# Image 0's head: squares and variance by 128 tokens, later variances summed over channels by TensorE, weight diagonals on ScalarE, a new order on four engines

**Profile.** The page is one execution under the profiler, slowest core; times in us unless marked ns, Lnnn a source line. Parts: engine busy times, 40 slices in busy tenths (PEclk is TensorE's granted clock), DMA queues, the critical chain, the costliest instruction groups (busy, mean ns, idle before and its releaser), DMA issues.

```text
span 296.9 us, 3796 instructions; the slowest of 8 cores (294.7 to 296.9 us)
## 1 busy us (share of the span) xinstructions
PE 285.0 (96%) x1370; PEld 153.7 (52%) x1370; DVE 237.7 (80%) x323; ACT 188.3 (63%) x262; POOL 160.9 (54%) x89
## 2 busy tenths in 40 slices
PE   8998989999999999999999999999999999999990
PEld 8533334445637865444444456886444444444470
DVE  0699999837999888888769968899999999833571
ACT  1458887695877401366366577795999959655710
POOL 0296688999970912899873050044082509996000
PEclk9999999999999999999999999999999999999997
DMA  6936985797050659331600502700000000027036
GB/s 173 328 91 80 221 262 102 181 271 250 40 141 0 178 110 210 105 40 35 174 5 0 142 0 79 205 0 2 0 0 0 3 0 1 2 68 214 1 88 196
DMA packets 25539, 29.69 MB, mean 100 GB/s; under 512 B 18480, under 2 KB 18608, under 8 KB 24496
## 3 DMA queue, kind: packets, MB, share of 16 engines
q1 hardware_dynamic: 25520, 29.45, 39.1%
HBM read 21.05 MB, written 4.19 MB: 85 GB/s over the span
## 4 chain that ended last, share of the span: by engine, by line
PE 67%; DVE 15%; POOL 10%; ACT 3%; issue 3%; DVEq 0%; POOLq 0%; ACTq 0%
PE ring L116 18%; PE ring L118 18%; PE ring L117 18%; POOL tokens L597 3%; POOL pair_sum L520 3%; DVE w L1203 2%; POOL total L526 2%; PE ring L1654 1%; PE ring L1687 1%; POOL sum_lo L533 1%; DVE k_max L1157 1%; PE qv_bank L116 1%; PE norm_bank L116 1%; PE qv_bank L118 1%; PE qv_bank L117 1%
## 5 line engine op out<-in xcount | busy, mean ns | idle before, releaser
L1325 DVE SCALAR_TENSOR_TENSOR h_lo<-ring,mlp_scales,h_hi 128x512 f16<-128x512 f32 x28 | 20.8, 746 | 13.5 <-ACT h_hi L701 13.2
L904 ACT ACTIVATE ring<-ring,fc1b,mlp_scales 128x512 f32<-128x512 f32 x32 | 23.9, 746 | 10.5 <-PE ring L118 10.4
L1203 DVE SCALAR_TENSOR_TENSOR w<-fc_staged,interp_taps,w 128x512 f32<-128x512 f32 x24 | 28.6, 1191 | 0.5
L116 PE MATMUL ring<-gq,xt_hi 128*128 128x512 f16 x64 | 24.3, 379 | 1.9 <-DMA xt_lo<-xn_lo 1.3
L116 PE MATMUL ring<-ek_hi,mt 128*128 128x512 f32 x64 | 25.6, 400 | 0.0
L118 PE MATMUL ring<-ek_hi,mt 128*128 128x512 f32 x64 | 25.0, 390 | 0.0
L116 PE MATMUL ring<-xn_hi,wq_hi 128*128 128x512 f16 x64 | 24.3, 380 | 0.6 <-ACT e_tmp L784 0.6
L117 PE MATMUL ring<-ek_lo,mt 128*128 128x512 f32 x64 | 24.9, 390 | 0.0
L116 PE MATMUL ring<-ll_hi,w_hi 128*128 128x512 f16 x64 | 24.3, 379 | 0.1
L118 PE MATMUL ring<-ll_hi,w_lo 128*128 128x512 f16 x64 | 24.3, 379 | 0.0
L117 PE MATMUL ring<-gq,xt_hi 128*128 128x512 f16 x64 | 24.3, 379 | 0.0
(11 more groups left out here) (278 smaller groups left out, 795.9 us busy)
## 6 DMA issues: line engine op xcount, KB each, us to landing
fc_staged<-in_fc_rows SPq DMA_DIRECT2D x8, 1024.0 KB, 7.2
tokens<-in_x SPq DMA_DIRECT2D x2, 2048.0 KB, 15.8
out_dram<-tokens SPq DMA_DIRECT2D x8, 512.0 KB, 4.1
w<-in_fc_t SPq DMA_DIRECT2D x2, 1024.0 KB, 7.9
centred<-in_x SPq DMA_DIRECT2D x1, 1024.0 KB, 10.5
staged<-in_wqkv_t SPq DMA_DIRECT2D x1, 1024.0 KB, 12.4
staged_v<-in_wqkv_t SPq DMA_DIRECT2D x1, 1024.0 KB, 7.5
wp<-in_wproj_t SPq DMA_DIRECT2D x1, 1024.0 KB, 5.9
```

The costliest lines, as they stand in the source:

```text
L116: nc.tensor.matmul(out, a_hi, b_hi, start=start, stop=False, skip_group_check=skip)
L904: nc.scalar.activation(hbank[i % RING], hbank[i % RING], ACT.Gelu, bias=fc1b[:, g:g + 1], scale=w1_undo).then_inc(h_act.sem, 1)
L1203: stt(to, fc1_st[:, u % 2, i, :], coef[:, m, i:i + 1], to, ALU.mult, ALU.add).then_inc(tap, 1)
L1325: stt(lo, hbank[i % RING], h_by, hi, ALU.mult, ALU.subtract).then_inc(h_lo_r.sem, 1)
```

**Starting point.**

- time, median of 3 (lowest to highest): 298.81 us (298.56 to 299.05)
- profiled execution: its time / span of its slowest core: 298.68 / 296.9 us
- busy: TensorE, VectorE, ScalarE, GpSimd: 285.0, 237.7, 188.3, 160.9 us
- TensorE busy in 10-20, 20-30, 30-40, 40-50 us: 9.68, 8.69, 9.34, 9.71 us
- VectorE busy in the same: 8.10, 9.76, 9.72, 9.55 us
- granted TensorE clock in 0-250 us, share of full speed: 1.00

**Task.**

```python
def _ln_c(v, eps=1e-6):                     # over the 512 channels of each token
    m = jnp.mean(v, axis=1, keepdims=True)
    s = jnp.var(v, axis=1, keepdims=True)
    return (v - m) / jnp.sqrt(s + eps)

x = x + conv(_ln_c(x), w_qkv, w_proj, b_proj)     # x: (16, 512, 32, 32)
# conv: q, k, v = split(w_qkv @ x); k = softmax over the 1024 tokens, q = softmax over a head's 64
#       channels; out = (q v^T) k, projected by w_proj, plus b_proj
t = to_tokens(x)
t = t + ffn(_ln_t(t), ...)                        # Haar, fc1, gelu, fc2, inverse Haar
```

**Modification.** The first 256 tokens are squared and their variance summed in two steps of 128. The variances of tokens 256-511 and 512-1023 are summed over the four channel groups by TensorE in PSUM; GpSimd's additions of squares are gone. The query and key weights' diagonals are made by ScalarE instead of VectorE. The third inverse handles one 128-token block for its columns instead of two. Warm-up products go from 8 to 6. TensorE, VectorE, ScalarE and GpSimd get a new order in the head.

```diff
-WARM_UP, WARM_MEAN = 8, 2
+WARM_UP, WARM_MEAN = 6, 2
# GpSimd
-            def first_square_sum(c):
-                q, s, t = min(c, 2), within(c), quarter(c)
-                pool.wait_ge(n0.squared, c + 1)
-                add(pair0[q][:, :, s], squares0[q][:, 0:2, s], squares0[q][:, 2:4, s], ALU.add).then_inc(n0.sq_added, 1)
-                pool.wait_ge(n0.sq_added, 2 * c - 1)
-                add(total0[:, 1, t], pair0[q][:, 0, s], pair0[q][:, 1, s], ALU.add).then_inc(n0.sq_added, 1)
...
-            first_square_sum(1)
             first_low(0)
-            first_square_sum(2)
-            first_square_sum(3)
+            weight_low(Q_PART, (0,))
             first_low(1)
-            weight_low(Q_PART, (0,))
             weight_low(Q_PART, (1,))
# ScalarE
+            def weight_diagonal(part):
+                act.wait_ge(ident_in, 16)
+                if part:
+                    act.wait_ge(w_spread, part)
+                act.wait_ge(w_row_max[part], 1)
+                nc.scalar.activation(diag[:, :], ident[:, :], ACT.Identity, scale=scale(part, 0),
+                                     bias=tiny[:, 0:1]).then_inc(w_diag, 1)
             def first_square(c):
-                act.wait_ge(n0.centred, c + 2)
                 if c == 0:
-                    nc.scalar.activation(squares_chunks, first_chunks, ACT.Square).then_inc(n0.squared, 1)
+                    for t in range(2):
+                        act.wait_ge(n0.centred, t + 1)
+                        nc.scalar.activation(squares_chunks[:, t], first_chunks[:, t],
+                                             ACT.Square).then_inc(n0.squared, 1)
                 else:
+                    act.wait_ge(n0.centred, c + 2)
...
             first_square(0)
+            first_guess(0)
             query_bound()
-            first_guess(0)
             q_exps(0, 0)
+            weight_diagonal(Q_PART)
             first_square(1)
             first_high(0)
+            weight_high(Q_PART, (0,))
             q_high(0, 0)
             q_exps(0, 1)
             first_guess(1)
             first_square(2)
             first_square(3)
             q_high(0, 1)
-            weight_high(Q_PART, (0,))
             first_high(1)
+            first_guess(2)
             q_exps(0, 2)
-            first_guess(2)
-            q_exps(0, 3)
-            q_high(0, 2)
             weight_high(Q_PART, (1,))
             first_high(2)
+            q_high(0, 2)
+            first_high(3)
+            q_exps(0, 3)
             weight_bound(K_PART)
-            first_high(3)
+            weight_diagonal(K_PART)
             q_high(0, 3)
# VectorE
             def first_inverse(q):
...
-                picked = first_guess_row(q)[1][:, 0:FT].rearrange("p (k n) -> p k n", k=2)
+                n = min(RAW - 2 * q, 2)
+                picked = first_guess_row(q)[1][:, 0:n * P].rearrange("p (k n) -> p k n", k=n)
...
             query_max()
-            weight_diagonal(Q_PART)
             first_inverse(0)
             q_shift_chunk(0, 0)
-            weight_scale(Q_PART)
+            query_join()
             first_centre(1)
             first_scale(0)
+            weight_scale(Q_PART)
             q_normal(0, 0)
             q_shift_chunk(0, 1)
             q_low(0, 0)
...
             q_normal(0, 1)
             first_inverse(1)
             first_scale(1)
+            q_low(0, 1)
             q_shift_chunk(0, 2)
-            q_low(0, 1)
-            q_shift_chunk(0, 3)
-            q_normal(0, 2)
             first_inverse(2)
             first_scale(2)
+            q_normal(0, 2)
+            first_scale(3)
             q_low(0, 2)
-            first_scale(3)
+            q_shift_chunk(0, 3)
+            q_shift_chunk(0, 4)
             q_normal(0, 3)
-            weight_diagonal(K_PART)
-            q_shift_chunk(0, 4)
             q_low(0, 3)
# TensorE
             def first_variance(q):
-                if q == 0:
-                    pe.wait_ge(n0.squared, 1)
-                    all_channels(var0[0].rearrange("p (t n) -> p t n", n=P),
-                                 lambda j: squares_chunks[:, :, j, :]).then_inc(n0.var, 1)
-                else:
-                    pe.wait_ge(n0.sq_added, (2, 6)[q - 1])
-                    pe.wait_ge(n0.centred, (3, 5)[q - 1])
-                    nc.tensor.matmul(var0[q], ones32, total0[:, 1, PART[q]], start=True, stop=True).then_inc(n0.var, 1)
+                pe.wait_ge(n0.squared, (3, 5)[q - 1])
+                all_channels(var0[q], lambda j: squares0[q][:, j, :]).then_inc(n0.var, 1)
+
+            def first_variance_chunk(t):
+                pe.wait_ge(n0.squared, t + 1)
+                return all_channels(var0[0][:, t * P:t * P + P], lambda j: squares_chunks[:, t, j, :])
...
             keep_warm(WARM_MEAN)
-            raw_query(0, range(0, 2))
-            first_variance(0)
-            raw_query(0, range(2, J))
+            first_variance_chunk(0)
+            raw_query(0, range(0, 1))
+            first_variance_chunk(1).then_inc(n0.var, 1)
+            raw_query(0, range(1, J))
+            raw_query(1, range(0, 2))
+            first_mean(1)
+            raw_query(1, range(2, J))
             weight_spread(Q_PART)
-            first_mean(1)
-            raw_query(1, range(J))
             raw_query(2, range(J))
             first_mean(2)
             first_variance(1)
```

More of the change, by code:

```diff
@@ L178, in program @@
         eps_t = sb("eps_t", [P, 1])
+        tiny = sb("tiny", [P, 1])
         small = sb("weight_scales", [P, 3, 6])
@@ L517, in _ @@
             nc.gpsimd.memset(eps_t[:, :], LN_T_EPS).then_inc(consts, 1)
+            nc.gpsimd.memset(tiny[:, :], 1e-30).then_inc(consts, 1)
             def pair_rows(x, added):
@@ L697, in _ @@
             nc.scalar.preload_act_table_set("natural_log_exp_and_others")
-            act.wait_ge(consts, 3)
+            act.wait_ge(consts, 4)
             def copy(to, source, **more):
@@ L1066, in query_max, with query_join, value_diagonal @@
                                         apply_absolute_value=True).then_inc(w_half_max, 1)
+            def query_join():
                 dve.wait_ge(w_half_max, 2)
                 tt(scale(Q_PART, 0), scale(Q_PART, 0), scale(Q_PART, 5), ALU.max).then_inc(w_row_max[Q_PART], 1)
[L1070 to L1075, removed]
+            def value_diagonal():
+                dve.wait_ge(w_spread, V_PART)
+                dve.wait_ge(w_row_max[V_PART], 1)
+                nc.vector.tensor_scalar(diag[:, :], ident[:, :], scale(V_PART, 0), 1e-30, ALU.mult, ALU.add).then_inc(w_diag, 1)
             def weight_scale(part):
@@ L1122, in first_inverse @@
                 dve.wait_ge(n0.inv_dev, q + 1)
-                picked = first_guess_row(q)[1][:, 0:FT].rearrange("p (k n) -> p k n", k=2)
-                stt(picked, var0[q][:, 0:FT].rearrange("p (k n) -> p k n", k=2), -0.5,
-                    ident[:, :].unsqueeze(1).broadcast_to((P, 2, P)), ALU.mult, ALU.mult).then_inc(on_diagonal, 1)
+                n = min(RAW - 2 * q, 2)
+                picked = first_guess_row(q)[1][:, 0:n * P].rearrange("p (k n) -> p k n", k=n)
+                dve.wait_ge(ident_in, 16)
+                stt(picked, var0[q][:, 0:n * P].rearrange("p (k n) -> p k n", k=n), -0.5,
+                    ident[:, :].unsqueeze(1).broadcast_to((P, n, P)), ALU.mult, ALU.mult).then_inc(on_diagonal, 1)
                 dve.wait_ge(on_diagonal, q + 1)
-                nc.vector.reduce_sum(inv_col[:, rows(q)], picked, AX.X).then_inc(inv_col_r, 1)
+                nc.vector.reduce_sum(inv_col[:, 2 * q:2 * q + n], picked, AX.X).then_inc(inv_col_r, 1)
             def first_scale(c):
@@ L1133, in first_scale @@
                 if q:
-                    dve.wait_ge(n0.sq_added, 2 * c)
                     stt(squares0[q][:, :, within(c)], first[q][:, :, within(c)], -0.5 * X_SCALE,
@@ L1386, in _ @@
                 if t == 6:
-                    weight_diagonal(V_PART)
+                    value_diagonal()
                 q_shift_chunk(0, t)
```

**Forecast.** TensorE was taken to bound the kernel; the third Gram chunk and the rest starting 1.7 to 2 us later, less up to 0.5 us taken back by later waits, gave about +1.5 us: 300.3 us, range 298.6 to 301.8.

**After the run.** Change in run time: +1.2%.

| | before | after |
|---|---|---|
| time, median of 5 runs | 299.05 us | 302.73 us |
| ratio, 95% interval | | 1.0121 (1.0104 to 1.0138) |
| profiled execution: time / span of its slowest core | 298.68 / 296.9 us | 302.53 / 300.8 us |
| spans of the eight cores | 294.7 to 296.9 us | 296.9 to 300.8 us |
| TensorE busy, slowest core | 285.0 us | 289.7 us |

In some executions of most of these kernels one die or both ran at a mean granted clock of about 0.9 or less and took 20 us or more longer: the ratios and the times called comparable leave them out, two of the five of after among them. The three others took 302.31, 302.53 and 302.73 us. On the means of the comparable executions the kernel became 3.6 us slower (302.5 against 298.9 us); 1.5 us was forecast.

The account below looks back on a forecast made before the run.

Parts of the forecast that it names:

- TensorE bounds the kernel, so the time moves with the head: Whole kernel: TensorE busy 285.0 of 296.9 us; time follows when it has image 0's head behind it, around 41 us.
- About +1.3 and +2.6 us of variance work: TensorE's variances: tokens 256 to 511 about +1.3 us, tokens 512 to 1023 about +2.6 us, 8 passes each instead of 2.
- Two warm-up products fewer, -0.9 us: TensorE's start: 4 passes of 0.24 us fewer, -0.9 us, leaving +3.0 us of work.
- The wait for the transposed low half should vanish: TensorE's 1.3 us head wait goes: GpSimd loses about 6 us of square sums, normalized tokens come about 1.5 us earlier.
- Alone this leaves +1.1 us: TensorE's head: what remains of +3.0 us of work once the transposed low half's wait vanishes, put at +1.1 us.
- The second wait will grow, the low half comes at about 40 us: Third Gram chunk: query low half at about 40 instead of 37.9 us; chunk and rest start 1.7 to 2 us later.
- Later waits of TensorE may take back up to 0.5 us: TensorE behind the head: later waits may take back up to 0.5 us of the later start.
- The sum of +1.5 us: Whole kernel: later third Gram chunk, less what later waits take back, gives about +1.5 us, 300.3 us.

Follow-up runs that it names:

- control: Changed kernel, chunk 2's query steps put back, join behind the tokens 512 to 1023 load and an added reduction, GpSimd's addition waiting for the join: 299.55 us, ratio 1.0027.
- the forced kernel: Changed kernel, chunk 2's query steps put back, join behind that load and a reduction, so it meets GpSimd's addition: no comparable execution, all eight 325.25 to 325.76 us.

**Why the prediction was right in direction and missed the size.**

**Main cause.** The kernel became 3.6 us slower (ratio 1.0121; 302.5 us against 298.9) mostly through two losses that come with the new order of the work. First, on VectorE the third 128-token chunk's query low half, which TensorE needs for its third Gram chunk, stands behind the third inverse deviation and both scales, and these wait for a longer variance. So TensorE waits 2.1 us instead of 0.6 us for it on every core, and on some cores its granted clock then falls to half speed for about 3 us, 1.3 to 1.7 us more. Second, on some cores the join of the query row maximum (VectorE takes the larger of two numbers in each partition) meets a GpSimd addition and lasts 2.2 us instead of 0.15 us. With the join kept apart from that addition, and nothing else changed, the kernel took 300.8 and 301.2 us; with chunk 2's query steps alone put back ahead of the third inverse 298.2 to 300.9 us; with both, 299.1 us (one execution), and 299.55 us (seven executions, ratio to before 1.0027) with a small extra wait beside them. So about 3 of the 3.6 us go away with those two losses.

This doesn't make the longer variance sums on TensorE free. Put into the kernel before in its old order, they cost 1.7 us by themselves (300.51 us). In the new order with both losses removed (the kernel of the seven executions), chunk 5, the first of TensorE's work behind the third Gram chunk, starts as early as before (40.96 against 40.95 us, means of eight cores). The new order can hide the sums; as it was written it lost that again. About 0.8 us stays: TensorE's last product of the kernel ends at 290.5 us there against 289.75 us before, and 0.6 us of that is a wait for a query low half ahead of chunk 6.

**"TensorE bounds the kernel, so the time moves with the head": right.** TensorE's first product of chunk 5 came 1.85 us later on the mean of the six cores whose join took 0.15 us (42.8 against 40.95 us), and its last product of the kernel ended 2.0 us later (291.8 against 289.75 us). Nothing was won back.

**"About +1.3 and +2.6 us of variance work": right.** The rows after have 8 passes in 1.89 us and 8 in 3.60 us where 2 in 0.59 and 2 in 1.02 us stood. Of these 3.9 us of work, 1.7 us reach the time when the sums alone are put into the kernel before: its waits of 1.2 us for the transposed low half and of 0.6 us for the third chunk's low half are gone there, which is most of the difference.

**"Two warm-up products fewer, -0.9 us": mis-sized.** The warm-ups end 0.8 us earlier, but the means behind them need the loads of the first tokens: they end 0.26 us earlier on the slowest core, which waits 0.26 us for its load, and 0.5 us earlier on the mean of the eight cores (6.55 against 7.03 us).

**"The wait for the transposed low half should vanish": right, with one reading wrong.** It is on no core of after. But of the 6 us of square sums only 2.0 us (1.27 and 0.72) stood ahead of GpSimd's first subtraction; the rest came behind it. On a core without the join's delay that subtraction starts at 18.5 instead of 20.8 us; on the slowest core it starts at 20.8 us in both kernels, and the wait is gone because TensorE arrives later.

**"Alone this leaves +1.1 us": a slip.** 3.0 us of work less the 1.3 us wait are 1.7 us; +1.1 us takes the 0.6 us wait out as well. The forecast doesn't rest on it, since it goes by the later start of the third Gram chunk.

**"The second wait will grow, the low half comes at about 40 us": right.** Forecast: the last variance ends about 31.4 us; on a core without the join's delay it ended at 31.35 us, the low half was ready at 40.0 us, and TensorE waited for it 2.1 us. The forecast was that the third Gram chunk and the rest start 1.7 to 2 us later: on the six ordinary cores the chunk started 2.3 us later (40.2 against 37.9 us on the mean) and what follows it 1.85 us later.

**"Later waits of TensorE may take back up to 0.5 us": wrong.** The sum of +1.5 us needs this, as 1.7 to 2 us less up to 0.5. TensorE's idle time from 45 to 280 us was 1.2 us before on seven of eight cores (1.7 on one) and 1.2 to 1.3 us after.

**What failed: the sum took one core for all eight.** It priced a shift that all cores share and gave it to the slowest core, with nothing for what strikes only some of them. With the 0.5 us that was not given back, this missing part is the difference between the forecast 1.5 us and the measured 3.6: with the join kept apart alone the kernel was 1.5 us faster. Two terms were missing.

- The join. The diff moves the join from 10.9 us, when GpSimd's additions had not begun, to 14 to 15 us, next to GpSimd's 128x1024 addition, which starts at 14.4 to 15.0 us. Both operands of the join lie in SBUF. Where it started 0.1 to 0.2 us behind the addition (cores 1 and 4) it lasted until the addition ended; where it started before, 0.15 us. Which happens depends on how early the loads are, and thus on the core. The Trainium skill says this on the page "SBUF — State Buffer", section "Who interferes with whom": "A DVE instruction with two SBUF inputs contends with a GpSimd instruction that reads SBUF" (DVE is VectorE); it calls the ports that the two share an exclusive lock, and says that the order of issue decides who blocks. The traces agree: 1.7 to 2.3 us on every core on which they overlapped, 0.15 us on every other. Forcing the overlap on all cores made TensorE start chunk 5 1.7 us later than in its control on cores whose clock stayed full, and the slowest core of a die 2.2 us slower.
- The clock. Behind the 2.1 us wait the granted clock fell to half speed on 1 of 8 cores of the changed kernel, and on 3 of 8 with the join kept apart. With chunk 2's steps put back the wait was gone, and from 40 to 48 us the clock stayed full on all 8. The changed kernel's slowest core lost 1.3 us by it.

A sign of the first stood in the trace of the kernel before. There VectorE's diagonal for the query weights, a 128x128 product with its operands in SBUF, started during a GpSimd 128x512 addition on all eight cores and always ended 0.07 to 0.1 us behind it. It took 1.17 to 1.21 us on the four cores where it started 0.15 to 0.2 us behind the addition's start, and 0.53 us on the one where it started 0.8 us behind. On core 4:

```profile
11.00 1.27 POOL L564 TENSOR_TENSOR w<-centred 128x512 f32<-128x512 f32 x1 [9.99 <-DMA centred<-in_x]
11.15 1.20 DVE L1075 TENSOR_SCALAR row_max_diagonal<-identity,weight_scales 128x128 f32<-128x128 f32 x1
```

On the slowest core of the trace they add up: 1.85 us of common shift, 2.2 us for the join (chunk 5 at 45.0 against 42.8 us) and 1.25 us for the clock (46.25 against 45.0 us) make 5.3 us behind the third Gram chunk. TensorE's end moved by 5.6 us. The span moved by only 3.9 us, because what follows TensorE's end, 7.1 us before, was 5.4 us here. This part of the span, 5.2 to 7.1 us by core in both kernels, hides or adds up to 1.9 us: the other core with the join's delay ended at 299.2 us, a core with neither loss at 299.3 us. So of the 300.8 us the two missing terms account for 1.5 us, not for the 3.45 us that they cost TensorE.

What stays open: what sets the part of the span behind TensorE's last product was not looked into. The two other comparable executions of the changed kernel (302.31 and 302.73 us) have no trace, so that their slowest cores had the join's delay or the half speed is likely from their times, not shown. And how often the clock falls behind a wait of 2.1 us is known from a few cores only.

**What to carry to other kernels.**

When an operation is moved in time on VectorE, ask what GpSimd is doing at its new place: a 128x1 operation on two SBUF operands can cost a whole GpSimd addition, and it is enough that it happens on one core of eight. A wait of TensorE of 1.7 to 2.1 us cost its own length and, on some cores, a stretch at half speed behind it, so the slowest core pays more than the rows of an ordinary one show. What strikes some cores only is best read from all eight cores, and from their longest span. A longer producer (here the last variance, 3.6 us) wants its consumers moved behind independent work, not ahead of it: with chunk 2's steps put back ahead of the third inverse and the join kept apart, the changed kernel was about 0.3% slower than before instead of 1.2%.

**What the runs showed of the hardware.**

- VectorE's maximum of two 128x1 operands in SBUF took 0.15 us alone and 1.7 to 2.3 us when it began during a GpSimd 128x1024 addition that reads SBUF; operations with one operand in PSUM were not held up by the same addition: a reduction of 128 columns took 0.28 us on core 0 of the forced kernel, begun 0.35 us behind the addition, and the subtraction of a mean took 1.21 us in the kernel before, from 16.44 us, during an addition of 14.84 to 17.19 us.
- Behind waits of TensorE of 2.1 us the granted clock fell to half on one and on three of eight cores, and not on the others with the same wait; the third Gram chunk took 3.9 to 4.3 us on those cores instead of 2.6 us. It also fell on the two cores at full clock that waited 1.7 us at 16 to 18 us (0.62 and 0.74 on the mean of 20 to 24 us), and not on the two that waited 1.4 us there.
- From TensorE's last product to the end of the span it took 5.2 to 7.1 us, on cores that do the same work.
